# A four-layer gated transformer kernel: a product-key output sum added one tile earlier with its negation on ScalarE, routed experts with four weight slots, and value products taken group by group

**Profile.** One profiled execution on the slowest core, in us unless ns is written; L12 is line 12 of the kernel. 1 busy time (PEld: TensorE's weight loads), 2 busy tenths in 40 slices (PEclk: granted clock), 3 DMA queues, 4 the chain that ended last, 5 costly groups with the idle time before them and its releaser, 6 DMA issues. The chain is left out here.

```text
span 2166.6 us, 43325 instructions
## 1 busy us (share of the span) xinstructions
PE 1844.3 (85%) x13052; PEld 1269.1 (59%) x13052; DVE 1263.8 (58%) x2891; ACT 1154.5 (53%) x2497; POOL 632.8 (29%) x552
## 2 busy tenths in 40 slices
PE   5689899789797887999999999999689699997452
PEld 4557556678787783665666566566455433334452
DVE  5633477348787856555554654655588677774221
ACT  4123355156554646785785785777257256664121
POOL 2000010147765743332232331332111311110333
PEclk9879899699999998999999999999799789999597
DMA  2200000000000000000000000000200000000101
GB/s 93 109 1 0 0 1 1 1 1 1 1 1 1 1 1 1 2 1 2 2 1 3 1 1 2 2 1 1 106 1 1 1 1 1 2 1 1 48 13 55
DMA packets 18757, 25.03 MB, mean 12 GB/s; under 512 B 1995, under 2 KB 15759, under 8 KB 17807
## 3 DMA queue, kind: packets, MB, share of 16 engines
q1 hardware_dynamic: 17551, 20.65, 2.8%
q0 software_dynamic: 1024, 2.10, 0.3%
HBM read 17.64 MB, written 5.11 MB: 10 GB/s over the span
## 5 line engine op out<-in xcount | busy, mean ns | idle before, releaser
L1350 POOL TENSOR_TENSOR l1f_sums<-l1f_sim 128x2048 f32<-128x2048 f32 x64 | 238.3, 3734 | 136.3 <-DVE l1f_chosen L1497 120.5
L1383 PE MATMUL ps<-l1f_diagonal,l1f_chosen 128*128 128x128 f32 x2048 | 239.9, 278 | 23.7 <-DVE l1f_chosen L1497 15.3
L1383 PEld LDWEIGHTS ps<-l1f_diagonal,l1f_chosen 128*128 128x128 f32 x2048 | 236.1, 194 | 33.1 <-DVE l1f_chosen L1497 17.5
L1940 DVE COPY l2x_probsT<-ps 128x256 f32<-128x256 f32 x256 | 108.7, 425 | 238.0 <-PE ps L1766 237.4
L1869 ACT ACTIVATE product_keys<-ps,l2x_neg_max 128x589 f32<-128x589 f32 x256 | 193.1, 754 | 64.0 <-DVE l2x_neg_max L1934 59.4
L1934 DVE TENSOR_REDUCE l2x_neg_max<-ps 128x1 f32<-128x589 f32 x256 | 194.6, 761 | 11.3 <-PE ps L1751 11.3
L2491 DVE TENSOR_REDUCE l3f_neg_max<-ps 128x2 f32<-128x1024 f32 x128 | 156.4, 1226 | 67.1 <-PE ps L2373 66.8
L1676 POOL TENSOR_TENSOR l2x_q_low<-early_experts,l2x_q_high 64x512 fp32r<-64x512 f32 x128 | 162.4, 1268 | 107.0 <-ACT l2x_q_high L1843 92.6
L1783 PE MATMUL ps<-l2x_probsT,product_keys 128*64 128x256 f32 (+1 forms) x1280 | 192.0, 398 | 1.0 <-ACT l2x_probsT L1878 1.0
L1766 PE MATMUL ps<-ident,product_keys 128*128 128x128 f32 (+1 forms) x1280 | 190.0, 278 | 1.3 <-ACT product_keys L1869 1.3
L1497 DVE SCALAR_TENSOR_TENSOR l1f_chosen<-l1f_sums,l1f_top,ps 128x1024 f32<-128x1024 f32 x128 | 157.6, 1273 | 34.8 <-ACT ps L1444 34.0
(11 more groups left out here) (432 smaller groups left out, 3481.8 us busy)
## 6 DMA issues: line engine op xcount, KB each, us to landing
early_experts<-in_l0f_w SPq DMA_DIRECT2D x2, 1024.0 KB
early_experts<-in_l3f_w SPq DMA_DIRECT2D x1, 2048.0 KB, 7.7
product_keys<-in_l3f_w SPq DMA_DIRECT2D x1, 2048.0 KB, 12.8
sorted_rows<-zeros SPq DMA_DIRECT2D x1, 1472.0 KB, 16.7
l3m_rows<-sorted_rows SPq DMA_DIRECT2D x4, 320.0 KB, 4.4
product_keys<-in_l1f_wq SPq DMA_DIRECT2D x1, 1024.0 KB, 7.1
product_keys<-in_l1f_wqT SPq DMA_DIRECT2D x1, 1024.0 KB, 9.1
sorted_y<-l3m_y SPq DMA_DIRECT2D x2, 512.0 KB, 3.2
```

The source lines that it names most:

```text
L1350: nc.gpsimd.tensor_tensor(sums[:, n % SUM_SLOTS].rearrange("p h (i j) -> p h i j", i=K), sim[:, t % 2, h:h + 2, :].unsqueeze(3).broadcast_ ...
L1383: ins = nc.tensor.matmul(TURNED[:, c * P:(c + 1) * P], chosen[:, n % CHOSEN_SLOTS, h % 2, c * P:(c + 1) * P], diagonal[:, t % 2, h, :], st ...
```

**Old kernel.**

| | us |
|---|---|
| time, median of 3 runs | 2169.49 (2166.07 to 2170.95) |
| the profiled execution's own time | 2168.51 |
| its span | 2166.6 |
| PE busy | 1844.3 (85%) |
| DVE busy | 1263.8 (58%) |
| ACT busy | 1154.5 (53%) |
| POOL busy | 632.8 (29%) |

**Computes.**

```python
# product keys: H = 8 heads, 32 + 32 keys, top 8 of the sums
sim = jnp.einsum('pbnhd,hkpd->pbnhk', q, keys)
sx, ix = jax.lax.top_k(sim[0], TOPK)
sy, iy = jax.lax.top_k(sim[1], TOPK)
all_scores = (sx[..., :, None] + sy[..., None, :]).reshape(b, n, H, TOPK * TOPK)
scores, pk = jax.lax.top_k(all_scores, TOPK)
h = gelu_new(jnp.einsum('bnd,bnhkd->bnhk', x, down_embed[indices]))
out = jnp.einsum('bnhk,bnhkd->bnd', jax.nn.softmax(scores, axis=-1) * h, up_embed[indices])
# last stage: attention of 16 heads of 8, then 8 experts, each token to one of them
scores = jnp.einsum('bhqd,bhkd->bhqk', q, k) / jnp.sqrt(jnp.float32(D))
o = jnp.einsum('bhqk,bhkd->bhqd', jax.nn.softmax(scores, axis=-1), v)
x = x + (o @ wo + bo)
hn2 = _layernorm(x, ln2_g, ln2_b).reshape(-1, h)
idx = jnp.argmax(hn2 @ gate_w + gate_b, axis=-1)
mid = jax.nn.relu(jnp.einsum('th,ehf->etf', hn2, w1) + b1[:, None, :])
y = jnp.einsum('etf,efh->eth', mid, w2) + b2[:, None, :]
return x + y[idx, jnp.arange(hn2.shape[0])].reshape(b, s, h)
```

**Change tried.**

- Product keys: `add` comes at the end of tile 4, 8 and 12 instead of 5, 9 and 13. The negated maxima are made by ScalarE behind the exponentials of the top scores, no longer by VectorE, which subtracts the maxima themselves.
- Routed experts: four slots for the copied weights instead of two. The gathered rows are added batch by batch, as their gathers land, and each batch of X is stored at once; before, one store followed all four additions.
- Last attention: the value products of a group's four steps are issued together, as 16 products of 512 columns, after the first step of the next group; before, eight products of 256 columns stood in every step. Their result goes into the rotating banks, now four, which also take the transposed scores. Five slots for exponentials (before three), two for values and for maxima (before four).

```diff
                 def top_exponentials(t):
                     act.wait_ge(shifted, t + 1)
                     nc.scalar.activation(top_exp[:], top_exp[:], ACT.Exp).then_inc(top_ready, 1)
+                    nc.scalar.activation(neg_max[:, t % 2, :], top[:, t % 2, :, 0], ACT.Copy, scale=-1.0).then_inc(negated, 1)
...
+                    if p == 0:
+                        act.wait_ge(negated, t + 1)
...
-                    chain(nc.vector.tensor_scalar(neg_max[:, t % 2, :], top[:, t % 2, :, 0], -1.0, None, ALU.mult))
-                    nc.vector.tensor_tensor(top_exp[:], top[:, t % 2], neg_max[:, t % 2].unsqueeze(2).broadcast_to([P, H, TOP]),
-                                            ALU.add).then_inc(shifted, 1)
+                    nc.vector.tensor_tensor(top_exp[:], top[:, t % 2], top[:, t % 2, :, 0].unsqueeze(2).broadcast_to([P, H, TOP]),
+                                            ALU.subtract).then_inc(shifted, 1)
...
-                    if t % NT == 1 and t > NT:
+                    if t % NT == 0 and t > 0:
                         add(t // NT - 1)
...
+    WEIGHT_SLOTS = 4
...
+                for b in range(B):
+                    sp.wait_ge(*finished.at(b + 1))
+                    sp.dma_start(k.out[b * SEQ:(b + 1) * SEQ, :].rearrange("(t p) d -> p t d", p=P),
+                                 X[:, b * NT:(b + 1) * NT, :]).then_inc(k.out_stored, 16)
...
-                    if j >= 2:
-                        pool.wait_ge(*down_ready.at(j - 1))
-                    nc.gpsimd.tensor_copy(w1_now[:, j % 2, :], w1[:, bass.ds(e, 1), :].rearrange("p o f -> p (o f)"))
-                    nc.gpsimd.tensor_copy(b1_now[:, j % 2, :], b1[:, bass.ds(e * C, C)])
-                    nc.gpsimd.tensor_copy(w2_now[:, j % 2], w2[:, bass.ds(e * C, C), :]).then_inc(placed, 1)
+                    slot = j % WEIGHT_SLOTS
+                    if j >= WEIGHT_SLOTS:
+                        pool.wait_ge(*down_ready.at(j - WEIGHT_SLOTS + 1))
+                    nc.gpsimd.tensor_copy(w1_now[:, slot, :], w1[:, bass.ds(e, 1), :].rearrange("p o f -> p (o f)"))
+                    nc.gpsimd.tensor_copy(b1_now[:, slot, :], b1[:, bass.ds(e * C, C)])
+                    nc.gpsimd.tensor_copy(w2_now[:, slot], w2[:, bass.ds(e * C, C), :]).then_inc(placed, 1)
...
                     nc.gpsimd.indirect_dma_start(mine[:, t, :], None, k.sorted_y,
-                                                 bass.IndirectOffsetOnAxis(ap=places[:, t:t + 1], axis=0)).then_inc(gathered, 16)
+                                                 bass.IndirectOffsetOnAxis(ap=places[:, t:t + 1], axis=0)).then_inc(gathered[t // NT], 16)
...
-                dve.wait_ge(gathered, 16 * T)
-                for b in range(B):
+                for b in range(B):
+                    dve.wait_ge(gathered[b], 16 * NT)
                     x = X[:, b * NT:(b + 1) * NT, :]
                     nc.vector.scalar_tensor_tensor(out=x, in0=mine[:, b * NT:(b + 1) * NT, :], scalar=gate, in1=x, op0=ALU.mult,
-                                                   op1=ALU.add)
+                                                   op1=ALU.add).then_inc(*finished.up())
...
-    LAG = 2
-    SLOTS, VALUE_SLOTS, PROB_SLOTS = 4, 4, 3
+    SLOTS, VALUE_SLOTS, PROB_SLOTS = 4, 2, 5
...
-        T_BANKS, OUT = 3, 7
+        T_BANKS = 4
 
         def probs(s):
-            return (early_probs[:, 0], early_probs[:, 1], late_probs)[s % PROB_SLOTS]
+            slots = (early_probs[:, 0], early_probs[:, 1], late_probs[:, 0], late_probs[:, 1], XNT[:].rearrange("p (r n) -> p r n", r=R))
+            return slots[s % PROB_SLOTS]
...
-                    if use[0] == "exp":
-                        pe.wait_ge(*expd.at(use[1] + 1))
-                    else:
-                        pe.wait_ge(*q_shifted.at(use[1] + 1))
+                    kind, n = use
+                    pe.wait_ge(*{"exp": expd, "turned": q_shifted, "sums": out_copied}[kind].at(n + 1))
...
-                def sums(s, half):
-
-                    n, c = divmod(s, NT)
-                    if half == 0:
-                        pe.wait_ge(*expd.at((s + 1) * R))
-                        if c == 0:
-                            pe.wait_ge(*v_placed.at(n + 1))
-                            if n >= 1:
-                                pe.wait_ge(*out_copied.at(n))
-                    q = slice(half * SEQ // 2, (half + 1) * SEQ // 2)
-                    for r in range(R):
-                        ins = nc.tensor.matmul(ps[rows_of(r), OUT, q], v_place[:, n % VALUE_SLOTS, c, r, :], probs(s)[:, r, q],
-                                               start=(c == 0 and half == 0), stop=(c == NT - 1), tile_position=(0, 32 * r),
-                                               skip_group_check=True)
-                    if half == 1:
-                        ins.then_inc(*summed.up())
+                def sums(n):
+
+                    bank = t_bank(("sums", n))
+                    free(t_uses[-1 - T_BANKS])
+                    pe.wait_ge(*expd.at((n + 1) * NT * R))
+                    pe.wait_ge(*v_placed.at(n + 1))
+                    for c in range(NT):
+                        for r in range(R):
+                            ins = nc.tensor.matmul(ps[rows_of(r), bank, :], v_place[:, n % VALUE_SLOTS, c, r, :], probs(n * NT + c)[:, r, :],
+                                                   start=(c == 0), stop=(c == NT - 1), tile_position=(0, 32 * r))
+                    ins.then_inc(*summed.up())
 
                 for j in range(LEAD):
                     for half in range(2):
@@ -2435,19 +2438,19 @@
                             score(j, r)
                     if j == NT:
                         turn_maxima(0)
-                for s in range(STEPS + LAG):
+                for s in range(STEPS):
                     for half, order in enumerate((FIRST_HALF, SECOND_HALF)):
-                        if s < STEPS:
+                        if s + LEAD < STEPS:
+                            before_scores(s + LEAD, half)
+                        for t, r in order:
+                            recompute(s, t)
                             if s + LEAD < STEPS:
-                                before_scores(s + LEAD, half)
-                            for t, r in order:
-                                recompute(s, t)
-                                if s + LEAD < STEPS:
-                                    score(s + LEAD, r)
-                        if s >= LAG:
-                            sums(s - LAG, half)
+                                score(s + LEAD, r)
+                    if s % NT == 0 and s >= NT:
+                        sums(s // NT - 1)
                     if s % NT == TURN and s // NT + 1 < N:
                         turn_maxima(s // NT + 1)
+                sums(N - 1)
...
+                out_uses = [n for n, use in enumerate(t_uses) if use[0] == "sums"]
+
+                def copy_out(n):
+                    act.wait_ge(*summed.at(n + 1))
+                    nc.scalar.copy(outT[:, n, :], ps[:, 4 + out_uses[n] % T_BANKS, :]).then_inc(*out_copied.up())
+
+                for s in range(STEPS):
+                    for at, r in enumerate(T_ORDER):
+                        if at == 0 and s >= PROB_SLOTS:
+                            act.wait_ge(*summed.at((s - PROB_SLOTS) // NT + 1))
+                        act.wait_ge(*recomputed.at(s * R + at + 1))
+                        nc.scalar.activation(probs(s)[:, r, :], ps[:, 4 + uses[s * R + at] % T_BANKS, :],
+                                             ACT.Exp).then_inc(*expd.up())
+                    if s % NT == 0 and s >= NT:
+                        copy_out(s // NT - 1)
+                copy_out(N - 1)
...
-            sp.dma_start(d["out"].rearrange("(t p) d -> p t d", p=P), k.X[:]).then_inc(stored, 16)
-            sp.wait_ge(stored, 16)
+            sp.wait_ge(k.out_stored, 16 * B)
```

More of the change, by code:

```diff
@@ L1326, in stage_l1_product_keys @@
         (own, multiplied, sim_ready, shifted, top_ready, inv_ready, diag_ready, sums_ready, exp_ready, chosen_ready, turned,
-         h_ready, active_ready, mixed_ready, out_ready, added) = [k.sem("l1f_" + n) for n in (
+         h_ready, active_ready, mixed_ready, out_ready, added, negated) = [k.sem("l1f_" + n) for n in (
             "own", "multiplied", "sim_ready", "shifted", "top_ready", "inv_ready", "diag_ready", "sums_ready", "exp_ready",
-            "chosen_ready", "turned", "h_ready", "active_ready", "mixed_ready", "out_ready", "added")]
+            "chosen_ready", "turned", "h_ready", "active_ready", "mixed_ready", "out_ready", "added", "negated")]
         SIM, OUT = 6, 7
@@ L2106, in routed_experts @@
         rows, xT = sb("rows", [P, J, P]), sb("xT", [P, 2, P])
-        w1_now, w2_now, b1_now = sb("w1_now", [P, 2, C * P]), sb("w2_now", [P, 2, C, P]), sb("b1_now", [P, 2, C])
+        w1_now, w2_now, b1_now = [sb(n, [P, WEIGHT_SLOTS, *shape]) for n, shape in (
+            ("w1_now", [C * P]), ("w2_now", [C, P]), ("b1_now", [C]))]
```

(44 more changed lines are left out.)

**Forecast.** TensorE was taken to bound the product keys. 2169 us less 43 (product keys), 30 (routed experts) and 4 (end), plus 5 (last attention), gave 2097 us; range 2080 to 2113 us.

**After the run.** Run time went down by 3.8%.

The changed kernel takes 2085.94 us (median of 4 runs, 2083.91 to 2094.61) against 2169.95 us before: a ratio of 0.9623, 95% interval 0.9607 to 0.964. It is faster by 84 us.

The account below looks back on a forecast made before the run.

Parts of the forecast that it names:

- the ordinary tiles of the product keys: Product keys: with the negation gone from VectorE, 1.0 to 1.3 us back in each of some 13 tiles, 15 us in all.
- the last attention: Last attention: eight halves at 1.3 us, 4.4 of products, 0.6 of turning: 15 us against 14.6; a loss of 5 us.
- the expert blocks: Routed experts: with four weight slots GpSimd (1.4 us per block) runs ahead of TensorE (2.2); 20 blocks give 30 us.
- the addition: Product keys, tiles 5, 9, 13: add one tile earlier ends three 8.97 us waits, 27 us, plus 1 us for cold starts.
- the end: After the last gather: only the last addition and a quarter store stay, giving 4 us.
- The other half of my argument: Last attention: bunched products idle VectorE some 3 us per 4.6 us burst; without them between, its 1.23 us reductions set the pace.
- The second forecast: Last attention, three rotating banks instead of four: the bank matters little, the stretch stays within 245.7 to 249 us.

**Why the forecast held in its sum, and where three of its terms were off.**

The forecast was 2097 us in a range of 2080 to 2113; the kernel took 2085.94. It moved by 84 us where 72 were forecast. That the sum came so close is in part luck: the ordinary tiles of the product keys gave 13 us less than forecast and the last attention 14 us more, and these two misses cancel. What is left are the expert blocks, 8.5 us above their forecast, and 3 us in the addition and the end.

**The main cause is two waits of TensorE that a small reordering and one buffer more took away.** With only the addition to X put back to tiles 5, 9 and 13 the product keys lengthen by 29.7 us; with only the weight slots put back to two the 23 expert blocks lengthen by 37.7 us. That is 67 of the 84 us. Of the remaining 17, 9.1 are in the last attention, 5.3 at the end and 1.9 in the ordinary tiles of the product keys, by the stretches of the two traces.

**The addition, forecast at 28 us, measured at 29.7: right in mechanism and, with two errors against each other, in size.** TensorE's output product of the next four tiles waited for an addition of 0.7 us which VectorE had last in its order of that tile: three waits of up to 9.0 us. One tile earlier that addition is done before anything asks for it, and no such wait is left in the trace. The forecast put 27 us on the waits and only 1 us on the slow start behind them. The slow starts cost 5 us: three times the output product took 3.4 to 3.75 us instead of 1.95, with the granted clock at 0.50, the lower of its two levels. Against that, the three tiles now wait about 1 us each for VectorE's selection of the largest sums (`choose`), as the others do; the forecast left that out.

**The expert blocks, forecast at 30 us, measured at 38.5: right in mechanism, too small in size.** With two slots GpSimd could copy only when a block's last product was over, and TensorE then stood 1.55 us. I priced a free-running block at 2.2 us, by adding up TensorE's rows as they stood behind a pause; it takes 1.90. In an unbroken run the next block's first products (`up`) follow a block's second products (`down`) after 0.89 us, though the row of the latter says 1.06 us busy: the tail of a row overlaps the next one, 0.17 us there and 0.06 us behind `up`, which a sum of rows counts twice. Another 0.06 us lie in `up` itself, which is slower after a pause (0.96 us to the turning of the next rows behind it, 0.90 without the pause). So the block fell from 3.68 to 1.90 us. For the 20 blocks counted that is 35.6 us where 30 were forecast; most of the rest is one block ahead of them, which went from 5.01 to 2.39 us and was not counted. Three slots already give the whole gain, 46.9 us for the blocks: GpSimd needs 1.4 us for a block's copies and has 1.90.

**The ordinary tiles of the product keys, forecast at 15 us, gave 1.9: this step failed.** I read the 2.34 us of the negation of eight numbers per row as its cost. It was a wait, which passed to the next instruction: after the change the subtraction takes 2.40 us instead of 0.23. In both kernels the long instruction ends within 0.1 us of GpSimd's running sum in all 16 tiles (in one of them 524.81 and 524.78 us before, 523.92 and 523.84 after), while VectorE's `max` (0.21 us), its reciprocal (0.20 us) and `choose` (1.27 us) run beside such sums without being held up. An ordinary tile fell only from 19.41 to 19.20 us. With VectorE free of both instructions, the exponentials of the top scores taken by ScalarE, the product keys shortened by a further 19.3 us and the kernel took 2068.44 us: more than the 15 I had forecast. The Trainium skill has the rule, SBUF — State Buffer, section "SBUF: two separate sides": VectorE in a 2-port mode or with two SBUF inputs and GpSimd take a shared pair of ports by an exclusive lock for a whole instruction, and the other "fully blocks" (with two inputs, against a GpSimd operation that reads SBUF, as the sum does). By that rule both the old instruction (a scalar operation from SBUF to SBUF) and the new one (two inputs in SBUF) can be held up, and the trace agrees, with 2.34 and 2.40 us.

**The last attention, forecast to lose 5 us, gained 9.1: this step failed.** I carried the price of the value products over almost unchanged, from 0.57 us for four products of 256 columns, as 4.4 us a group. Issued together they take 3.57 us a group instead of eight times 0.57, or 4.56 us: 1.0 us less. Cut into 256 columns but still issued together they took 3.59 us, so the price was not in their size but in standing between scores, about 0.12 us each time; the scores work on row groups of TensorE's array and the value products on column groups. The Trainium skill, TensorEngine Tiling (Array Packing), "Key Properties", says that changing the tiling mode drains TensorE; the trace fits that, though no run here shows the drain by itself. The other half of my argument held in kind: VectorE stands 3.41 us during the 16 products in a row and TensorE waits up to 0.61 us for it afterwards, so the rest of a group grew from 10.0 us (14.57 less 4.56) to 10.43. Its size was too large: I took 1.3 us for each of the eight half steps of a group's scores, and they take 1.23 us (4.77 and 5.08 us for four each), the length of one of VectorE's reductions. I also added 10.4, 4.4 and 0.6 us up to 15 where they make 15.4; added rightly the forecast loss would have been larger still. The group fell from 14.57 to 14.00 us, and 16 times 0.57 is the 9.1 us.

**What I had left out of that sum is the fourth bank.** With three rotating banks of PSUM instead of four, and the products still together, the attention took 275.4 us (one run), more than the 254.8 before the change. The scores and the turning of a group take 12.05 us instead of 10.43. My reading is that before, the products between the scores gave ScalarE the time to empty a bank, and that together they no longer do. The trace bears out a part of it: TensorE's weight loads stood 20.2 us behind ScalarE's exponentials with three banks and 4.9 us with four, about half of the 29.7 us; how the rest comes about stays open. Nor was this the old use of the banks: before, three banks rotated and the value products had a fourth to themselves, and no run bunches the products on that arrangement. The second forecast, made before that run, that the bank matters little, was wrong.

**The end, forecast at 4 us, measured at 5.3: right.** One addition of 0.75 us is left behind the last gather instead of four in 2.74 us, and the last store carries a quarter of the bytes and lands in 2.4 us instead of 5.1: from the last addition to the end of the span are 2.9 us instead of 6.2.

**What to carry to other kernels.**

When an instruction takes ten times what its size asks, look at what another engine ends in the same 0.1 us before giving the time to the instruction: moving it hands the wait on to the next one. Ask of every wait of the busiest engine where in its releaser's order the awaited instruction stands; one of 0.7 us cost 30 us here by standing last. Here one slot more than the two that the consumer holds was worth the whole wait, as the producer is faster (1.4 against 1.90 us a block), and the next one nothing; and work that stands between other work may be what gives a third engine its time, so bunch it only with the buffers that replace that time.

**What the runs showed of the hardware.**

- A VectorE subtraction of 128x64 elements in SBUF took 2.40 us when it came up during a GpSimd sum of 4.02 us, ending with it, 3.62 us when it came up at the start of a sum, and 0.23 us with no sum running. A negation of 128x8 elements took 2.34 us beside a sum. Beside such sums a VectorE `max` on 128x64 took 0.21 us and a reciprocal of 128x8 0.20 us.
- Value products on 32-column groups cost 0.57 us per four of 256 columns between scores on 32-row groups, and 0.45 us among themselves.
- After a pause of 8.97 us the output product of a tile took TensorE 3.75 us instead of 1.95, with the granted clock at 0.50 instead of 1.00; the granted clock over the product keys rose from 0.95 to 0.99 when the three pauses went.
